# Overflow tokens of a mixture of experts: pieces of 32 tokens for up to four experts at once, in place of whole tiles of 128

## The edit

Each expert keeps one item of 128 tokens. Tokens from the 129th on go in pieces of 32 (`SUB`), each for one expert; a quad is four pieces. A quad is one gather of 128 rows; its matmuls keep 32 tokens each as the stationary operand, stream one expert's weights past them, 512 columns wide, and write 32 partitions of one PSUM bank. So the hidden layer of a quad has tokens on partitions and is turned over (`quad_back`) before w2. At least two quads are run. The weights of the first quad are loaded behind those of items 61 to 64, and its steps stand between the four slices of the shared tiles 12 to 15; each further quad waits for its own steps in a loop. Tiles 12 to 15 now leave through `xsh`, as 0 to 11 do (`NZ` = 16), so their stores, and the reading back of the first tile for `combine`, come behind them. The arithmetic of the item numbers follows.

```diff
 NSH = NT // 2
 SHG = 4
+NZ = NSH + SHG
+SUB = P // 4
 HR = 6
 NW = 4
...
-        def turns(eng):
-
-            return eng.value_load(nov[0:1, 0:1], min_val=E1 // NW - 1, max_val=NI1 // NW - 1)
+        def quads(eng):
+
+            return eng.value_load(nov[0:1, 0:1], min_val=2, max_val=NOV)
...
-            with eng.Fori(first, nt + 1) as k:
+            with eng.Fori(first, E1 // NW) as k:
                 for q in range(NW):
...
-            with s.Fori(E1 // NW, turns(s) + 1) as k:
+            def over_up(q, e):
+                for j, nm in enumerate(("L1_ffn_w1", "L1_ffn_w3")):
+                    s.dma_start(w13[:, q, :, j * F1:(j + 1) * F1],
+                                a[nm][ds(e, 1)].rearrange("o (k p) f -> p (o k) f", p=P)).then_inc(qwl, 16)
+
+            def over_down(q, e):
+                s.dma_start(w2[:, q], a["L1_ffn_w2"][ds(e, 1)].rearrange("o (k p) d -> p (o k) d", p=P)).then_inc(qvl, 16)
+
+            def expert(j):
+                return s.value_load(ovf[0:1, ds(j, 1)], min_val=0, max_val=E1 - 1)
+
+            es = [s.value_load(ovf[0:1, q:q + 1], min_val=0, max_val=E1 - 1) for q in range(NW)]
+            for q in range(NW):
+                s.wait_ge(up, E1 - NW + q + 1)
+                over_up(q, es[q])
+                if q:
+                    s.wait_ge(yd, E1 - NW + q)
...
+            over_down(NW - 1, es[NW - 1])
+            for n in range(NSH, NZ):
+                s.dma_start(xt[:, n % XB, :], xmid[n * P:(n + 1) * P, :]).then_inc(xl[n % XB], 16)
+            with s.Fori(1, quads(s)) as k:
+                es = [expert(k * NW + q) for q in range(NW)]
+                s.wait_ge(qup, k)
                 for q in range(NW):
-                    e = s.value_load(ovf[0:1, ds(k * NW + (q - E1), 1)], min_val=0, max_val=E1 - 1)
-                    up_load(s, k * NW + q, k, q, e)
-                    down_load(s, k * NW + q, k, q, e)
+                    over_up(q, es[q])
+                s.wait_ge(qdown, k)
+                for q in range(NW):
+                    over_down(q, es[q])
+            for n in range(NSH, NZ):
+                s.wait_ge(zd, n + 1)
+                s.dma_start(xsh[n * P:(n + 1) * P, :], z[:, n % 2, :]).then_inc(sz[n % 2], 16)
             for u in range(2):
-                s.wait_ge(sz[u], 16 * len(range(u, NSH, 2)))
+                s.wait_ge(sz[u], 16 * len(range(u, NZ, 2)))
             for n in range(NT + XB):
                 m = n - XB
                 if m >= 0:
                     s.wait_ge(cd, m + 1)
                     s.dma_start(tile_rows(out, m), co[0:rows_of(m), m % XB, :]).then_inc(cst[m % XB], 16)
                 if n < NT:
-                    src = xsh if n < NSH else xmid
+                    src = xsh if n < NZ else xmid
                     s.dma_start(xt[:, n % XB, :], src[n * P:(n + 1) * P, :]).then_inc(xl[n % XB], 16)
...
+            def over_gather(k):
+                q_.indirect_dma_start(g[:, 0, :], None, tab3,
+                                      bass.IndirectOffsetOnAxis(slot[:, E1 + k:E1 + k + 1], 0)).then_inc(qgot, 16)
+            over_gather(0)
+            nq = quads(q_)
+            for k in range(1, NOV):
+                with q_.If(nq > k):
+                    q_.wait_ge(qturned, k)
+                    over_gather(k)
...
-                wait(t, zd, min(n, NSH) - 1)
-                wait(t, cd, n - 1 if n > NSH + 1 else 0)
+                wait(t, zd, min(n, NZ) - 1)
+                wait(t, cd, n - 1 if n > NZ + 1 else 0)
...
+            def quad_turn(k):
+                t.wait_ge(qgot, k * 16 + 16)
+                for kt in range(KT):
+                    ins = tens.transpose(qX[:, kt * P:(kt + 1) * P], g[:, 0, kt * P:(kt + 1) * P], K.ident[:])
+                ins.then_inc(qturned, 1)
+
+            def quad_up(k):
+                t.wait_ge(qcop, k + 1)
+                t.wait_ge(qwl, k * (32 * NW) + 32 * NW)
+                wait(t, qyc, k)
+                for kt in range(KT):
+                    for q in range(NW):
+                        ins = tens.matmul(qH[q * SUB:(q + 1) * SUB, :], xT[:, 0, kt, q * SUB:(q + 1) * SUB],
+                                          w13[:, q, kt, :], start=(kt == 0), stop=(kt == KT - 1), skip_group_check=True)
+                ins.then_inc(qup, 1)
+
+            def quad_back(k):
+                t.wait_ge(qhd, k + 1)
+                for c in range(FT):
+                    ins = tens.transpose(qX[:, c * P:(c + 1) * P], sg[:, 1, c * P:(c + 1) * P], K.ident[:])
+                ins.then_inc(qback, 1)
+
+            def quad_down(k):
+                t.wait_ge(qhc, k + 1)
+                t.wait_ge(qvl, k * (16 * NW) + 16 * NW)
+                for c in range(FT):
+                    for q in range(NW):
+                        ins = tens.matmul(qH[q * SUB:(q + 1) * SUB, :], hT[:, 0, c, q * SUB:(q + 1) * SUB],
+                                          w2[:, q, c, :], start=(c == 0), stop=(c == FT - 1), skip_group_check=True)
+                ins.then_inc(qdown, 1)
+
+            t.wait_ge(yc, E1)
+            quad_turn(0)
+            shared_up(t, G1, 0)
+            quad_up(0)
+            shared_up(t, G1, 1)
+            quad_back(0)
+            shared_up(t, G1, 2)
+            quad_down(0)
+            shared_up(t, G1, 3)
+            with t.Fori(1, quads(t)) as k:
+                quad_turn(k)
+                quad_up(k)
+                quad_back(k)
+                quad_down(k)
+            for j in range(G1 + 1, len(groups)):
                 for f in range(KT):
                     shared_up(t, j, f)
-                    if f == 0 and j > G1:
+                    if f == 0:
                         shared_down(t, j - 1)
             shared_down(t, len(groups) - 1)
...
+            def quad_in(k):
+                c_.wait_ge(qturned, k + 1)
+                nc.scalar.activation(xT[:, 0], qX[:].rearrange("p (k t) -> p k t", k=KT), ACT.Copy).then_inc(qcop, 1)
+
+            def quad_sig(k):
+                c_.wait_ge(qup, k + 1)
+                nc.scalar.activation(sg[:, 0, :], qH[:, 0:F1], ACT.Sigmoid).then_inc(qsg, 1)
+
+            def quad_mid(k):
+                c_.wait_ge(qback, k + 1)
+                nc.scalar.activation(hT[:, 0], qX[:, 0:F1].rearrange("p (c t) -> p c t", c=FT), ACT.Copy).then_inc(qhc, 1)
+
+            def quad_out(k):
+                c_.wait_ge(qyc, k + 1)
+                c_.dma_start(ys[ds((k + E1) * P, P), :], y[:, 0, :]).then_inc(qst, 16)
+
+            quad_in(0)
             shared_act(G1 * KT)
+            quad_sig(0)
+            shared_act(G1 * KT + 1)
+            quad_mid(0)
+            shared_act(G1 * KT + 2)
+            quad_out(0)
+            shared_act(G1 * KT + 3)
+            nq = quads(c_)
+            with c_.Fori(1, nq) as k:
+                quad_in(k)
+                quad_sig(k)
+                quad_mid(k)
+                quad_out(k)
             for q in range(NW):
-                c_.wait_ge(st[q], nt * 16 + 16)
+                c_.wait_ge(st[q], 16 * (E1 // NW))
+            c_.wait_ge(qst, nq * 16)
 
             nc.scalar.activation(fin[:], K.part[0:1, :], ACT.Copy).then_inc(allst, 1)
-            for c in range(G1 * KT + 1, len(groups) * KT):
+            for c in range(G1 * KT + 4, len(groups) * KT):
...
-            ch(vv.tensor_single_scalar(ni[:, 1], ni[:, 0], 7, ALU.arith_shift_right))
+            ch(vv.tensor_single_scalar(ni[:, 1], ni[:, 0], 5, ALU.arith_shift_right))
             ch(vv.tensor_copy(ovt[:], ni[:, 1]))
-            ch(vv.tensor_scalar(ovt[:], ovt[:], 0.0, None, ALU.max))
+            ch(vv.tensor_scalar(ovt[:], ovt[:], -3.0, 0.0, ALU.add, ALU.max))
             ch(vv.tensor_tensor_scan(ovi[:], ovt[:], zero[:], 0.0, ALU.add, ALU.add))
-            ch(vv.tensor_scalar(ovx[0:1, 0:1], ovi[0:1, E1 - 1:E1], float(E1 - 1), None, ALU.add))
+            ch(vv.tensor_scalar(ovx[0:1, 0:1], ovi[0:1, E1 - 1:E1], 3.0, 8.0, ALU.add, ALU.max))
             ch(vv.tensor_copy(nov[:], ovx[0:1, 0:1]))
             ch(vv.tensor_single_scalar(nov[:], nov[:], 2, ALU.arith_shift_right))
             ch(vv.tensor_tensor(ovx[:], ovi[:], ovt[:], ALU.subtract))
             ch(vv.tensor_scalar(zero[:], ovi[:], K.part[:], None, ALU.is_le))
-            ch(vv.tensor_reduce(oq[:], zero[:], AX.X, ALU.add))
-            vv.tensor_scalar(oq[:], oq[:], float(E1 - 1), None, ALU.min).then_inc(oqd, 1)
+            ch(vv.tensor_reduce(ovc[:, 0:1], zero[:], AX.X, ALU.add))
+            ch(vv.tensor_scalar(upper[:], K.part[:], float(P), None, ALU.add))
+            ch(vv.tensor_scalar(zero[:], ovi[:], upper[:], None, ALU.is_le))
+            ch(vv.tensor_reduce(ovc[:, 1:2], zero[:], AX.X, ALU.add))
+            vv.tensor_scalar(ovc[:], ovc[:], float(E1 - 1), None, ALU.min).then_inc(oqd, 1)
...
-            ch(vv.tensor_copy(qi[:, 0], pos[:]))
+            ch(vv.tensor_scalar(far[:], pos[:], P - 0.5, None, ALU.is_gt))
+            ch(vv.tensor_scalar(item[:], exf[:], float(P), None, ALU.mult))
```

(130 more changed lines are left out.)

## The program it belongs to

```python
h = x + gat(layernorm(x)); h = h + expert_choice_ffn(layernorm(h)); h = h + sage(layernorm(h))   # before the part changed
xf = layernorm(h)                                     # 3125 tokens x 512
scores = jax.nn.sigmoid(xf @ gate_w.T)                # 64 experts
top_scores, top_idx = jax.lax.top_k(scores, 2)
top_scores = 2.5 * top_scores / (top_scores.sum(-1, keepdims=True) + 1e-20)
# each expert takes its tokens in order, at most 1024 (buf: expert x place x 512)
h1 = jax.nn.silu(jnp.einsum('ecd,edh->ech', buf, w1)) * jnp.einsum('ecd,edh->ech', buf, w3)   # 512 -> 256
y = jnp.einsum('ech,ehd->ecd', h1, w2)                                                       # 256 -> 512
routed = sum over the two experts of a token: top_score * y
shared = jax.nn.silu(xf @ sw1) * (xf @ sw3) @ sw2     # 512 -> 512 -> 512
out = h + shared + routed
```

## Where the time went without the edit

| what | value |
| --- | --- |
| time, median of 3 runs | 2388.6 us (2385.56 to 2394.14) |
| the profiled execution's span | 2392.9 us |
| TensorE (PE) busy | 2009.4 us, 84% |
| VectorE (DVE) busy | 1416.6 us, 59% |
| ScalarE (ACT) busy | 1020.9 us, 43% |
| GpSimd (POOL) busy | 1027.6 us, 43% |
| moved by DMA | 537.31 MB, mean 225 GB/s |

### Its profile

One profiled execution on the slowest core, in us unless ns is written; L12 is line 12 of the kernel. 1 busy time (PEld: TensorE's weight loads), 2 busy tenths in 40 slices (PEclk: granted clock), 3 DMA queues, 4 the chain that ended last, 5 costly groups with the idle time before them and its releaser, 6 DMA issues. The chain is left out here.

```text
span 2392.9 us, 35675 instructions
## 1 busy us (share of the span) xinstructions
PE 2009.4 (84%) x8716; PEld 1279.8 (53%) x8716; DVE 1416.6 (59%) x3001; ACT 1020.9 (43%) x3220; POOL 1027.6 (43%) x1051
## 2 busy tenths in 40 slices
PE   5957888888887625259999999897899999999998
PEld 4745666666665313124433444354346888888544
DVE  6646888988888762476666656577852222222343
ACT  2325777777776603465666656344001111111000
POOL 1037777777772404257777777300001111111331
PEclk9978999999999657779999999999999999999999
DMA  5547888888883734777777777785316999999652
GB/s 147 124 151 240 243 246 237 244 239 241 244 235 94 287 107 99 192 249 223 224 224 225 223 223 225 246 283 180 123 53 214 361 368 365 366 366 364 226 191 88
DMA packets 276214, 537.31 MB, mean 225 GB/s; under 512 B 43507, under 2 KB 121947, under 8 KB 275859
## 3 DMA queue, kind: packets, MB, share of 16 engines
q0 software_dynamic: 80544, 261.97, 37.4%
q1 hardware_dynamic: 177043, 240.65, 29.5%
q10 hardware_dynamic: 18464, 32.84, 4.0%
HBM read 449.56 MB, written 86.57 MB: 224 GB/s over the span
## 5 line engine op out<-in xcount | busy, mean ns | idle before, releaser
L852 POOL DMA_INDIRECT g_G<-tab,src_of_item x440 | 445.6, 1013 | 178.6 <-issue 109.1
L917 PE MATMUL g_psA<-g_G,g_oh 128*128 128x261 f32 x1760 | 444.1, 399 | 61.7 <-DVE g_G L1067 48.7
L1222 PE MATMUL g_psA<-g_G,g_oh 128*128 x832 | 387.5, 608 | 76.2 <-SPq L1178 69.0
L1162 POOL DMA_INDIRECT g_G<-tab,src_of_tile x392 | 371.0, 946 | 165.7 <-issue 82.0
L974 ACT ACTIVATE g_G<-g_G 128x64 f32<-128x64 f32 x1760 | 425.1, 336 | 0.0
L1265 DVE TENSOR_TENSOR acc<-acc,g_psA 128x512 f32 x416 | 285.7, 687 | 186.1 <-PE g_psA L1222 145.4
L917 PEld LDWEIGHTS g_psA<-g_G,g_oh 128*128 128x128 f32 x1760 | 327.0, 194 | 125.5 <-DVE g_G L1067 62.4
L1222 PEld LDWEIGHTS g_psA<-g_G,g_oh 128*128 128x128 f32 x832 | 146.4, 190 | 294.4 <-issue 293.1
L2441 PE MATMUL mo_bank<-mo_xT,mo_w 128*128 128x128 f32 x2304 | 269.1, 275 | 0.3 <-ACT mo_xT L2478 0.3
L2344 POOL DMA_INDIRECT mo_g<-tab,mo_slot x72 | 68.1, 946 | 456.9 <-PE mo_bank L2431 325.0
L2441 PEld LDWEIGHTS mo_bank<-mo_xT,mo_w 128*128 128x128 f32 x2304 | 263.0, 192 | 1.0 <-ACT mo_xT L2478 0.5
(11 more groups left out here) (425 smaller groups left out, 2532.4 us busy)
## 6 DMA issues: line engine op xcount, KB each, us to landing
mo_w<-in_L_ffn_w SPq DMA_DIRECT2D x216, 512.0 KB, 8.5
ys<-mo_y ACTq DMA_DIRECT2D x72, 256.0 KB, 5.6
g_ot<-reld SPq DMA_DIRECT2D x27, 512.0 KB, 5.8
ys<-sg_zeros SPq DMA_DIRECT2D x24, 512.0 KB, 4.5
g_G<-tab,src_of_item POOLq DMA_INDIRECT x440
g_pen<-pend SPq DMA_DIRECT2D x216, 32.0 KB
tab<-fi_row SPq DMA_DIRECT2D x25, 261.0 KB, 2.7
xmid<-at_x SPq DMA_DIRECT2D x25, 256.0 KB, 5.1
```

The lines of the kernel that those rows point to most:

```text
L852: q.indirect_dma_start(G[:, j % RING, :], None, tab0, bass.IndirectOffsetOnAxis(K.src[:, j:j + 1], 0)).then_inc(gs[g % 3], 16)
L917: ins = tens.matmul(psA[u][:, f, 0:HW], oh[:, n % OR, h, :], G[:, r + h, f * HW:(f + 1) * HW], start=(h == 0), stop=(h == SUP - 1))
L1162: g.indirect_dma_start(G[:, (j + 1) % MR, :], None, table, bass.IndirectOffsetOnAxis(K.src1[:, j:j + 1], 0)).then_inc(got[j % MR], 16)
L1222: tens.matmul(psA[n % MB][:], oh[:, n % MO, :], G[:, ds(tile1 % MR, 1), :].rearrange("p o d -> p (o d)"), start=True, stop=True).then_inc( ...
```

## A guess before measuring

The prediction took TensorE to set the time where the change acts. Its terms, -45.8 us for eight items, +6 and +10 for two quads and +7 for combining, gave -23 us: 2366 us, range 2349 to 2390.

## On the chip

New time over old: 0.9926, so faster.

| | before | after |
| --- | --- | --- |
| time, median | 2387.3 us (4 runs, 2385.6 to 2394.1) | 2370.8 us (4 runs, 2369.7 to 2374.0) |
| the profiled execution's span | 2392.9 us | 2372.2 us |
| TensorE (PE) busy | 2009.4 us | 1976.2 us |
| moved by DMA | 537.31 MB | 536.30 MB |

The ratio of after to before is 0.9926, with a 95% interval of 0.9905 to 0.9947: the change makes the kernel 0.7% faster, some 18 us.

A forecast was written before the change was run, and what follows sets the result against it.

The forecast's parts named there:

- The 8 items behind the 64th lie wholly on the path: Item stage: TensorE sets the time, 5.73 us per item back to back, so removing 8 items frees 45.8 us.
- The four pieces of a quad run at once on the quarters of TensorE's columns: Quad matmuls on TensorE: the four column quarters overlap, so matmuls take about 3.6 + 1.7 us, with turns 5.9 us.
- The forecast for that case, 2398 us: Quad matmuls: quarters do not overlap, two quads cost 16 us more each; slower by over 0.3% had chance 0.14.
- Two quads suffice: Overflow beyond 128 tokens: few tokens per expert fit one piece, so two quads are taken.
- The forecast of 17 us for it: A third quad: loads 4 MB, then 2 MB, largely exposed; about 17 us more, 2382 us.
- The first quad costs 6 us, the second 10: Behind the items: first quad hides waits behind shared slices, +6 us; second stands alone with handovers between matmuls, +10 us.
- The combining costs 7 us: Combining: waits for tiles 12 to 15 stores and rereading, gathers serve 16 tiles rather than 12 before PSUM tiles; +7 us.

## Review

### Why the prediction was right

It forecast 2366 us, 23 us less than before, and 2370.8 us were measured, 0.74% less. The mechanism was right too, in its main terms; that there would be no more than two quads was in part luck. Its terms, one by one:

- The 8 items behind the 64th lie wholly on the path, 45.8 us. Right: the items end 46.4 us earlier, 0.6 us of it from ahead of them, and with those items taken out of the old kernel, and nothing put in, it took 0.9802 of its time, 47 us less (40 to 54). This is the main cause of the gain: eight items of 5.73 us each went away, with 1024 rows for tokens that fit eight pieces of 32, at most 256 rows.
- The four pieces of a quad run at once on the quarters of TensorE's columns, so a quad's matmuls cost 3.6 + 1.7 us, not four times as much. Right, and the whole gain hangs on it: the up matmuls take 3.57 us and the down matmuls 1.85 us in the first quad; with all pieces forced onto one quarter they took 13.85 and 6.98 us, and the kernel 1.0039 times the time before. The forecast for that case, 2398 us, is 1.004 of the time before, and was met. The trace before the change could not show this overlap. It was backed by the Trainium skill, "TensorEngine Tiling (Array Packing)", Key Properties, by which different tiles execute loads and matmuls in parallel; the traces agree, with 3.57 us on four quarters against 13.85 on one.
- Two quads suffice. Right: two were run. It was a guess from the count of items alone, and the riskiest one, so here luck had a part: with a third quad forced the kernel took 0.9996 of the time before, since that quad waits 9.8 us for its weights. The forecast of 17 us for it was what the ratios show.
- The first quad costs 6 us, the second 10. A little low: 7.4 and 11.5 us, together 18.9 instead of 16. The first also waits 0.8 us for the last copy of the items, and each shared slice right behind quad matmuls took 7.07 or 7.08 us instead of 6.87. In the second, the down matmuls took 3.61 us, not 1.85: TensorE had been busy for 0.44 us of the 2.4 us before them, and its granted clock in them was 0.53. This is the term of the sum that was too small.
- The combining costs 7 us, because it waits for the stores and the rereading of tiles 12 to 15 and has 16 tiles to fetch before those whose shared part lies in PSUM. Right in size, 6.8 us: TensorE waits 14.1 us behind the quads instead of 8.3, and 7.9 of them for one thing, the PSUM bank of tile 18, which is free only when 17 tiles are combined. With four banks in place of two this wait was gone, and the kernel took 0.9865 of the time before in place of 0.9926. The way of tiles 12 to 15 through memory does hold the combining up: GpSimd stops fetching for 13.7 us until the first tile is combined. But the prediction left out what it spares: with that way taken back the stop was gone, TensorE stood still for 33 us instead, and the kernel took 0.9981 of the time before.

The sum of the profiled executions is -46.4 + 18.9 + 6.8 = -20.7 us, the ratio of the runs says 18 us, with an interval from 13 to 23 us; the forecast was 23. The quads were put 3 us too low; the rest of the difference lies within what the runs scatter.

### What to carry to other kernels

Where work comes in small pieces with weights of their own, four pieces of 32 tokens on the quarters of the columns cost TensorE 3.57 + 1.85 us of matmuls, what one padded item of 128 costs (3.57 + 1.72); but each piece still brings its whole weights, so the loads must fit behind other work, as they did for two quads (no wait for weights shown) and not for a third (9.8 us). Change the quarter with every matmul, or after two float32 ones, which cost nothing in one run; changing it after four cost 5.2 us in each up product. When work is moved from behind a wait to ahead of it, look at what used to fill that wait: here another two PSUM banks, and work between the steps of the second quad, were worth 1.0% more, about as much again as the change itself had brought (0.7%).

### What the runs showed of the hardware that was not expected

The times of matmuls to different quarters of the columns do not fit a strict order of starts. In runs of eight instructions to one quarter the 32 up matmul instructions took 8.8 us; if the first instruction for the next quarter could start only with the eighth of the one before, it would be (3 x 7 + 8) x 0.43 = 12.5 us, with the 0.43 us that each takes when all go to one quarter (13.85 / 32). In runs of four they took 3.68 us by the timeline, like in fully mixed order, where the same count gives 10.8 us (one run), and the down product in runs of four took 1.87 us, where it gives 5.6 us. The Trainium skill, "TensorE: Matmul & The Clock Gate", Part 3 (Packing small matmuls), has matmuls as a strict queue that starts in program order; these times do not fit that, and the measurement decides. The same part gives 2.38 times for three column tiles; four gave 3.9 times here (13.85 against 3.57 us).

The clock fell after short gaps, but not after all of them. The stretches of the kernel after with the first quad's down matmuls, the second quad's up, and its down (busy us of each engine, then granted clock, DMA share, GB/s):

```profile
2215.89:2217.74 1.85, 1.85 (x17) 0.41 (x17) 1.15 (x2) 0.60 (x1) 0.00 (x0) 1.00 0.00 0
2226.63:2230.30 3.67, 3.64 (x32) 1.10 (x32) 0.25 (x1) 0.00 (x0) 0.00 (x0) 1.00 0.00 0
2232.66:2236.27 3.61, 3.61 (x17) 0.69 (x17) 0.00 (x0) 0.00 (x0) 0.00 (x0) 0.53 0.00 0
```

The third ran almost wholly at the lower level, 1.2 instead of 2.4 GHz, and took twice the time of the first. The gaps of the second quad before it, 1.39 us and, around the short turn, 2.4 us with 0.44 us of work, are short. With shared down products in those gaps the same matmuls took 1.85 us. But the gaps alone do not decide it. With all pieces on one quarter the second quad had the same gaps, 1.39 us and 2.35 us with 0.44 us of work, behind 13.9 us of up matmuls instead of 3.6; and in the third quad of the kernel with three the last gap was 2.42 us with 0.45 us of work. The gap and the down matmuls behind it, first of the second quad on one quarter, then of the third quad:

```profile
2255.06:2257.41 2.35, 0.44 (x2) 0.20 (x3) 0.84 (x2) 0.77 (x2) 0.00 (x0) 1.00 0.00 0
2257.41:2264.46 7.05, 7.04 (x17) 1.74 (x17) 0.00 (x0) 0.00 (x0) 0.00 (x0) 1.00 0.01 2
```

```profile
2245.05:2247.47 2.42, 0.45 (x4) 0.21 (x3) 0.84 (x2) 0.77 (x2) 0.00 (x0) 1.00 0.00 0
2247.47:2249.32 1.85, 1.85 (x16) 0.42 (x17) 0.00 (x0) 0.00 (x0) 0.00 (x0) 1.00 0.00 0
```

Both kept the full clock. What tells these cases apart stays open.
